# Attention values for two head pairs in one stretch, in every second round

### What does this kernel compute?

```python
def attn(x, W1, b1, W2, b2, Wg, bg, Wo, bo):          # 16 heads of 64
    h = silu(x @ W1.T + b1) @ W2.T + b2
    q, k, v = split(h @ Wg.T + bg, 3)                 # each (b, n, 1024), then by heads
    dots = einsum('bhid,bhjd->bhij', q, k) * 64 ** -0.5
    dots = where(j >= i + 64, -inf, dots)             # token i sees the keys j < i + 64
    out = einsum('bhij,bhjd->bhid', softmax(dots), v)
    return out.transpose(0, 2, 1, 3).reshape(b, n, 1024) @ Wo.T + bo

def ffn(x, w1, b1, w2, b2):
    return gelu(x @ w1 + b1) @ w2 + b2                # 128 -> 512 -> 128

x = x + attn(layernorm(x))
x = x + ffn(layernorm(x))
```

### What does the change do?

Values are computed in odd rounds alone: round u (odd) does the values of pair u-3 into a bank of the ring, and right behind them those of pair u-2 into the values' own bank. The output projections of both follow in the next even round. Transposed probabilities get a second buffer, chosen by the parity of the pair; each row of the probabilities is cut from 1024 to 896 columns to make room. The banks of K and Q change places with the parity of the pair, and one task moves to another round in several places. ScalarE has the exponentials of both sequences ahead of K and Q in odd rounds, with one evacuation of values between them and the other after the transposes; VectorE has the second reciprocals earlier in odd rounds. The number and shape of the matmuls stay the same.

```diff
+T_COLS = 7 * P
...
-        work = sb("work", [P, 12 * 512])
+        work = sb("work", [P, 8 * T_COLS])
...
-        probs = work[:, 0:8 * 512].rearrange("p (r c) -> p r c", r=4)
-        probs_t = work[:, 8 * 512:12 * 512].rearrange("p (h c) -> p h c", h=2)
+        probs = work[:, 0:4 * T_COLS].rearrange("p (r c) -> p r c", r=4)
+        probs_t = work[:, 4 * T_COLS:].rearrange("p (n h c) -> p n h c", n=2, h=2)
...
-        FIRST_V_PS = (pv_ps, o_ps)
+        FIRST_V_PS = (pv_ps,)
...
-        TASKS = {0: (("v", 0, 2), ("v", 0, 3)), 1: (("v", 0, 4), None), 2: (("v", 0, 5), ("tx", 1, 0)),
-                 3: (("v", 0, 6), ("m1", 1, 0)), 4: (("v", 0, 7), None), 5: (("ty", -1, 0), None),
-                 6: (("m2", 1, 0), None), 7: (("v", 1, 0), ("v", 1, 1))}
+        TASKS = {0: (("v", 0, 1), ("v", 0, 2)), 1: (("v", 0, 3), None), 2: (("v", 0, 4), ("tx", 1, 0)),
+                 3: (("v", 0, 5), None), 4: (("v", 0, 6), ("m1", 1, 0)), 5: (("ty", -1, 0), None),
+                 6: (("v", 0, 7), ("m2", 1, 0)), 7: (("v", 1, 0), None)}
         def home(kind, i):
-            return 1 if kind in ("q", "tx", "m1", "ty") or (kind == "v" and i in (1, 3)) else 0
+            return 0 if (kind, i) in (("v", 1), ("v", 4), ("v", 6), ("v", 7)) or kind == "kq"[1 - i % 2] else 1
...
@@ -451,9 +456,11 @@
                     inverse_deviations(it + 1, mv_ready, rstd_step, rstd_ready)
                 if u in F_MOMENTS_AT and last:
                     inverse_deviations(F_MOMENTS_AT.index(u), f_mv, f_rstd_step, f_rstd)
-                if not (first and u < 2):
+                if u % 2 and not (first and u == 1):
+                    values_parts(n - 3, (u - 3) % PAIRS)
+                normalise(n * 2 + 1, 2 * u + 1)
+                if u % 2 and not (first and u == 1):
                     values_parts(n - 2, (u - 2) % PAIRS)
-                normalise(n * 2 + 1, 2 * u + 1)
                 if first and u == 0:
                     wqk_low(2)
                 if first and u == 1:
...
@@ -555,6 +562,8 @@
                 kind, it, i = task
                 if kind == "v":
                     pe.wait_ge(v_ready, it * 8 + i + 1 - V_FIRST)
+                elif kind == "values":
+                    pe.wait_ge(o_f32_ready, it * PAIRS + i + 1)
                 elif kind in "qk":
                     pe.wait_ge({"q": q_ready, "k": k_ready}[kind], it * 8 + i + 1)
                 else:
...
@@ -663,14 +672,14 @@
                 pe.wait_ge(v_ready, it * 8 + p // 4 * 4 + 4 - V_FIRST)
                 if first and p == 0:
                     pe.wait_ge(v_first, V_FIRST)
-                if not (first and p == 0):
-                    pe.wait_ge(o_f32_ready, pair)
+                if ps is pv_ps and not (first and p == 1):
+                    pe.wait_ge(o_f32_ready, pair - passed)
                 for b in range(2):
                     for j in range(2):
                         for hd in (j, 1 - j):
                             head = (2 * p + hd) * HEAD_DIM
                             to = slice(b * SEQ + PV_TO[b][j][0], b * SEQ + PV_TO[b][j][1])
-                            dst, src = pv_ps[hd * HEAD_DIM:(hd + 1) * HEAD_DIM, to], probs_t[:, hd, slice(*PT_KEYS[b][j])]
+                            dst, src = ps[hd * HEAD_DIM:(hd + 1) * HEAD_DIM, to], probs_t[:, p % 2, hd, slice(*PT_KEYS[b][j])]
                             last = pe.matmul(dst, v[:, 2 * b + j, head:head + HEAD_DIM], src,
                                              start=j == 0, stop=j == 1)
                 last.then_inc(pv_done, 1)
...
@@ -748,9 +757,14 @@
                 for b in range(2):
                     scores(it, u, b, first)
-                if not (first and u < 2):
-                    values(*pair_before(it, u, 2), first and u == 2)
+                if u % 2 and not (first and u == 1):
+                    group_of, p = pair_before(it, u, 3)
+                    free(held[0])
+                    held[0] = ("values", group_of, p)
+                    values(group_of, p, first, ring[0])
+                    values(*pair_before(it, u, 2), first, pv_ps, 1)
                 if last and u == PAIRS - 1:
+                    free(held[0])
                     f_transpose_x(1)
                 before, p = pair_before(it, u, 1)
                 if first and u in (0, 1, 3):
...
@@ -763,20 +777,21 @@
                         transposes(before, 2 * p + b, True)
                 if first and u == 0:
                     pe.wait_ge(wv_ready, 1)
-                    for i in range(2):
+                    for i in range(V_FIRST):
                         do(("v", it, i), FIRST_V_PS[i])
-                if first and u == 1:
+                if first and u == 2:
                     pe.wait_ge(wv_ready, 2)
-                if first and u == 3:
+                if first and u == 4:
                     pe.wait_ge(wo_ready, 1)
-                if not (first and u < 3):
-                    out_projection(*pair_before(it, u, 3), first)
+                if u % 2 == 0 and not (first and u < 4):
+                    for n in (4, 3):
+                        out_projection(*pair_before(it, u, n), first)
                 for task in tasks(it, u, first, last):
                     if task:
                         run(task)
             def group(it, first=False, last=False):
-                held = [("k", it, 0), ("q", it, 0)] if first else [("v", it, 0), ("v", it, 1)]
+                held = [("k", it, 0), ("q", it, 0)] if first else [("q", it, 0), ("v", it, 0)]
                 for u in range(PAIRS):
                     unit(it, u, first, last, held)
...
@@ -850,6 +865,7 @@
             f_hidden(0, 0, 0)
             pe.wait_ge(f_xnt, 1)
             f_hidden(0, 0, 1)
+            out_projection(end, PAIRS - 4, False)
             values(end, PAIRS - 2, False)
             out_projection(end, PAIRS - 3, False)
             for b in range(2):
...
@@ -916,15 +932,15 @@
                     act.wait_ge(m2_done, it + 1)
                     identity(h_hi[:, :], ps[:, :], B_2).then_inc(h_hi_ready, 1)
-            def probs_t_out(g, b):
+            def probs_t_out(g, b, p):
                 act.wait_ge(t_done, g * 2 + 1)
-                act.copy(probs_t[:, 0, slice(*PT_COPIED[b])], s_ps[b][0][:, slice(*T_SPAN[b])]).then_inc(pt_ready[0], 1)
-
-            def values_out(pair, p, first):
+                act.copy(probs_t[:, p % 2, 0, slice(*PT_COPIED[b])], s_ps[b][0][:, slice(*T_SPAN[b])]).then_inc(pt_ready[0], 1)
+
+            def values_out(pair, p, first, ps=pv_ps):
                 act.wait_ge(pv_done, pair + 1)
                 if not (first and p == 0):
                     act.wait_ge(o_ready, pair)
-                identity(o_f32[:, :], pv_ps[:, :], B_QKV + 2 * PAIRS + p).then_inc(o_f32_ready, 1)
+                identity(o_f32[:, :], ps[:, :], B_QKV + 2 * PAIRS + p).then_inc(o_f32_ready, 1)
             def projection_out(it):
                 act.wait_ge(om_done, it + 1)
...
@@ -977,19 +993,25 @@
                     evacuate(("k", it, 1))
                     evacuate(("q", it, 1))
                 exponentials(n * 2, 2 * u)
-                if not (first and u < 2):
-                    values_out(n - 2, (u - 2) % PAIRS, first and u == 2)
+                if u % 2:
+                    if not (first and u == 1):
+                        values_out(n - 3, (u - 3) % PAIRS, first, ring[0])
+                    exponentials(n * 2 + 1, 2 * u + 1)
                 if not (last and u == PAIRS - 1 or first and u == 0):
                     evacuate(("k", *pair_after(it, u)))
                     evacuate(("q", *pair_after(it, u)))
                 if last and u == PAIRS - 1:
                     f_xnt_out(1, 1)
-                exponentials(n * 2 + 1, 2 * u + 1, (0,))
+                if u % 2 == 0:
+                    exponentials(n * 2 + 1, 2 * u + 1, (0,))
                 if not (first and u == 0):
-                    probs_t_out(n * 2 - 2, 0)
-                exponentials(n * 2 + 1, 2 * u + 1, (1,))
+                    probs_t_out(n * 2 - 2, 0, u - 1)
+                if u % 2 == 0:
+                    exponentials(n * 2 + 1, 2 * u + 1, (1,))
                 if not (first and u == 0):
-                    probs_t_out(n * 2 - 1, 1)
+                    probs_t_out(n * 2 - 1, 1, u - 1)
+                if u % 2 and not (first and u == 1):
+                    values_out(n - 2, (u - 2) % PAIRS, first, pv_ps)
                 task = tasks(it, u, first, last)[0]
                 if task:
                     evacuate(task)
...
@@ -1208,13 +1230,16 @@
             def unit(it, u, first, last):
                 n = it * PAIRS + u
+                odd_task = None if u % 2 else tasks_before(it, u, first, last)[0]
+                if odd_task and odd_task[0] != "v":
+                    evacuate(odd_task)
                 row_maxima(n * 2, 2 * u, first)
                 if first and u == 0:
                     dve.wait_ge(wq_scaled, 2)
```

(37 more changed lines are left out.)

### What does the profiler show before the change?

How to read it: one execution, slowest core, us unless ns; L and a number is a source line. 1 busy time by engine, 2 the same in 40 slices (tenths; PEclk the granted TensorE clock), 3 DMA queues, 4 the chain that set the end, 5 groups by cost and what they waited for, 6 DMA issues and landing times.

```text
span 1153.2 us, 32969 instructions
## 1 busy us (share of the span) xinstructions
PE 1138.8 (99%) x9553; PEld 937.1 (81%) x9553; DVE 904.1 (78%) x3533; ACT 1018.6 (88%) x3072; POOL 857.9 (74%) x1694
## 2 busy tenths in 40 slices
PE   7899999999999999999999999999999999999998
PEld 6788788888888888888888888888888888877887
DVE  8777777777777777777778778777777777887996
ACT  6789888898988988888989898898889888988997
POOL 6797877878787878778787878787887878784120
PEclk9899999999999999999999999999999999999999
DMA  6200000000000000000000000000000000000112
GB/s 188 56 1 2 1 1 0 0 0 0 0 0 0 0 0 0 0 0 0 0 0 0 0 0 0 0 0 0 0 0 0 0 0 0 1 2 5 42 42 59
DMA packets 13122, 11.58 MB, mean 10 GB/s; under 512 B 672, under 2 KB 10400, under 8 KB 13088
## 3 DMA queue, kind: packets, MB, share of 16 engines
q1 hardware_dynamic: 13088, 11.16, 3.3%
HBM read 6.96 MB, written 4.19 MB: 10 GB/s over the span
## 4 chain that ended last, share of the span: by engine, by line
PE 96%; ACT 2%; DVE 1%; issue 1%; POOL 0%; DVEq 0%; POOLq 0%
PE bank L674 18%; PE bank L641 18%; PE bank L213 15%; PE bank L655 14%; PE bank L214 13%; PE bank L215 13%; PE bank L651 1%; ACT work L891 1%; PE bank L606 1%; PE bank L571 1%; PE bank L682 1%; PE bank L706 1%; POOL work L408 0%; ACT k_hi L882 0%; ACT q_hi L901 0%
## 5 line engine op out<-in xcount | busy, mean ns | idle before, releaser
L891 ACT ACTIVATE work<-work,row_min 128x192 f32<-128x192 f32 (+1 forms) x1024 | 482.1, 473 | 107.1 <-DVE row_min L1114 106.1
L408 POOL TENSOR_SCALAR work<-work,inv_sum 128x256 f32<-128x256 f32 (+2 forms) x1024 | 436.2, 440 | 161.2 <-DVE inv_sum L1123 159.4
L1114 DVE CUSTOM_DVE_ANT_0 work<-bank,mask 128x192 f32<-128x192 f32 (+1 forms) x512 | 169.6, 388 | 126.6 <-PE bank L641 123.6
L674 PE MATMUL bank<-work,v 128*64 128x256 f32 (+1 forms) x2048 | 222.7, 360 | 0.0
L655 PE MATMUL bank<-ident,work 128*128 128x128 f32 x1536 | 203.1, 273 | 1.4 <-DVE row_min L1114 1.4
L891 ACT ACTIVATION_READ_ACCUMULATOR work<-work,row_min 128x1 f32 x1024 | 193.6, 189 | 0.0
L655 PEld LDWEIGHTS bank<-ident,work 128*128 128x128 f32 x1536 | 179.4, 141 | 16.7 <-issue 1.8
L674 PEld LDWEIGHTS bank<-work,v 128*64 128x64 f32 x2048 | 136.1, 137 | 60.1 <-issue 1.0
L418 POOL TENSOR_TENSOR o_lo<-o_f,o_hi 128x512 fp32r<-128x512 f32 x128 | 165.6, 1293 | 10.7
L1114 DVE CUSTOM_DVE_ANT_0 work<-bank,mask_turned 128x192 f32<-128x192 f32 (+1 forms) x512 | 168.7, 386 | 0.0
L641 PE MATMUL bank<-k_hi,q_hi 64*128 64x192 f32 (+1 forms) x1024 | 159.2, 306 | 2.0 <-DVE q_lo L1085 0.7
(11 more groups left out here) (151 smaller groups left out, 2430.9 us busy)
## 6 DMA issues: line engine op xcount, KB each, us to landing
out<-x_all SPq DMA_DIRECT2D x15, 256.0 KB, 2.3
x_all<-in_wgt SPq DMA_DIRECT2D x2, 448.0 KB, 4.3
x_all<-in_wgt SPq DMA_DIRECT2D x2, 256.0 KB, 4.3
late_raw<-in_wot SPq DMA_DIRECT2D x1, 512.0 KB, 6.0
late_raw<-in_fw SPq DMA_DIRECT2D x2, 256.0 KB, 6.5
x_all<-in_x SPq DMA_DIRECT2D x2, 128.0 KB, 2.2
x_all<-in_x SPq DMA_DIRECT2D x1, 256.0 KB, 5.8
out<-x_all SPq DMA_DIRECT2D x2, 128.0 KB, 1.9
```

What stands on the lines that cost most here:

```text
L408: last = pool.tensor_scalar(a, a, scale, 1.0, ALU.mult, ALU.mult)
L674: last = pe.matmul(dst, v[:, 2 * b + j, head:head + HEAD_DIM], src, start=j == 0, stop=j == 1)
L891: last = act.activation(a, a, ACT.Exp, bias=row_min[:, s % 4, n:n + 1], scale=-1.0, accum_out=row_sum[:, s % 4, n:n + 1])
L1114: last = dve.tensor_tensor_reduce(out=probs[:, s % 4, PROBS_OFF[hd][i]:PROBS_OFF[hd][i] + KEYS[i]], in0=s_ps[s % 2][hd][:, M_OFF[i]:M_OFF[ ...
```

### How long did it take before?

| | |
|---|---|
| device time, median of 3 runs | 1154.19 us (1153.73 to 1154.96) |
| profiled execution's own time | 1154.99 us |
| its span in the profile | 1153.2 us |
| TensorE matmul (PE) | 1138.8 us busy, 99% |
| TensorE weight load (PEld) | 937.1 us, 81% |
| ScalarE (ACT) | 1018.6 us, 88% |
| VectorE (DVE) | 904.1 us, 78% |
| GpSimd (POOL) | 857.9 us, 74% |
| chain that ended last | PE 96%, ACT 2%, DVE 1%, issue 1% |

### What did the forecast say?

TensorE was taken to set the pace. Saved transitions of 6.4 us, less 1.5 us for waits in odd rounds, left a gain of 4.9 us and 1149.3 us, 8 times in 10 between 1141 and 1159 us.

### Did it help?

Slower: a run takes 3.0% more time than it did.

The changed kernel takes 1189.61 us (median of 4 runs, 1188.56 to 1190.74) where the kernel before takes 1154.37 us: a ratio of 1.0305, 95% interval 1.029 to 1.032. The forecast was 1149.3 us, between 1141 and 1159.

The account below looks back on a forecast made before the run.

Parts of the forecast that it names:

- the stall in odd rounds: End of odd rounds: second half of the next scores waits 0.1 to 0.3 us where the task is short; 1.5 us in all.
- TensorE sets the pace: Whole kernel: TensorE busy without a gap through the rounds; gain only where one kind of matmul follows another.
- the way to the slow side: Odd rounds: VectorE and ScalarE miss the scores' point by 0.2 us more than saved, 64 times; near 1161 us; slower 0.20.
- the breaks: TensorE's changes of matmul kind: 0.09 us entering values, 0.10 us at the second K matmul behind them; 0.19 us saved.
- just fits: Odd round's end: copies and transpose done about 9.5 us in, second half of next scores needs that buffer near 9.4 us.
- 0.10 us for each double round: Transitions around values: 0.19 us saved less 0.09 us for scores followed by K; 64 double rounds, 6.4 us.
- the first of these, 0.09 us: Scores followed directly by K in double rounds: a new break costing 0.09 us, as from a task to scores.
- a cost of leaving the values: Second K matmul behind values: 0.34 us after the first where the next step is 0.24 us, 0.10 us lost.

### Why was the prediction wrong: the stall in odd rounds was taken for 1.5 us and was 32 us?

**The main cause.** The kernel got 35.2 us slower because in every odd round the next scores wait for VectorE's copy of transposed probabilities, which frees their banks. That copy stands behind the low parts of K and Q, which stand behind ScalarE's evacuations of K and Q, and these now come later: after all eight exponentials, and behind matmuls of K that TensorE starts later. With VectorE's low parts cut from 512 to 64 columns in odd rounds (the others left out), and nothing else altered, the changed kernel took 1157.5 us instead of 1189.6 us; the same cut in the kernel before left it at 1154.3 us, where 1154.9 us was measured without it.

**What was right.** TensorE sets the pace of the kernel before, and the change takes no matmul away. The forecast saw the new chain and named it as the way to the slow side: high part of Q at 7.4 us into an odd round (measured 7.5), copies of probabilities behind it. It put 1161 us on that case. That sum does not fit its words: 0.2 us more than the breaks give back, 64 times, are 12.8 us and 1167 us; 1161 us goes with 0.1 us a round. The measured time lies beyond both.

**The step that failed.** The forecast set the copy against the next scores, found that it "just fits" (copies done at 9.5 us, needed at 9.4 us), and took off 1.5 us for the whole kernel. The measured chain of an odd round, from its scores on, is: high part of K from 6.21 us, low part of K from 6.91, low part of Q from 7.58, the copy from 8.24, next scores at 8.93 us. TensorE has work until 8.5 us, and until 8.2 us in the round whose task is the transposed output, by the lengths of these rounds where the wait is gone. The stretch from the task's start to the next scores grew from 0.80 to 1.21 us where the task is a block of V, and from 0.53 to 1.21 us where it is the transposed output; there are 4 odd rounds in each of 16 groups. The forecast thought only of the second half of the scores, and of 0.1 to 0.3 us in rounds with a short task. The first half, the scores of the first sequence, waited already, and it did so in all of them: the term put at 1.5 us was worth 32.1 us.

**Which part of the change makes the chain long.** Two parts do. One is ScalarE's order: with K and Q evacuated after half of the second exponentials instead of after all of them, and VectorE's second reciprocals back at the end of the round, the changed kernel took 1172.4 us, 17.2 us less, and its odd rounds 8.54 us; in another round of each group a new wait of TensorE, for GpSimd, took back some 0.56 us, about 9 us in all. And the kernel before with nothing but the changed order of ScalarE and VectorE in odd rounds took 1227.2 us in its one run, 72.8 us more. The other is the double stretch of values, 3.18 us instead of 1.66 us ahead of K's matmuls: with the better order ScalarE had to wait for K, whose evacuation could start 5.77 us into the round and not at 4.3 us, and the chain behind it still ended after TensorE's other work. With the low parts cut short in that kernel as well it took 1162.7 us, 9.7 us less again. The two parts are not a sum: the late exponentials fill in part time in which ScalarE would have waited for K in any case, and put off its evacuation only from 5.77 to 6.21 us.

**The gain that was hoped for.** The forecast had 0.10 us for each double round, 6.4 us in all. A saving within the values is there: two pairs of values in one stretch take 3.18 us against two times 1.66 us, about 0.15 us less. But scores followed directly by K bring the same two breaks back. In an even round TensorE's timeline of the changed kernel has

```profile
532.25 0.31 PE L650 MATMUL bank<-k_hi,q_lo 64*128 64x256 f32 x2
532.48 0.50 PE L214 MATMUL bank<-both_hi,w_hi 128*128 128x512 f32 x1
532.82 0.40 PE L215 MATMUL bank<-both_lo,w_hi 128*128 128x512 f32 x1
533.05 0.39 PE L216 MATMUL bank<-both_hi,w_lo 128*128 128x512 f32 x1
```

K starts 0.23 us after the last scores (steady step 0.12 us), and the second K matmul is 0.34 us behind the first (steady step 0.23 us). The forecast booked the first of these, 0.09 us, and took the second for a cost of leaving the values, while it comes with K after either. So what a double round saves there is the 0.15 us within the values, more than the 0.10 us that was booked and for another reason.

It doesn't show in the time, because other stretches of TensorE grew. With the wait nearly taken away by the short low parts, a group of eight rounds takes 63.83 us against 63.77 us before, and the kernel 1157.5 against 1154.9 us. Added up from the starts of the matmuls in one group of each (group 7, which is like the others of the loop), the values take 0.65 us less and the output projections 0.24 us less; the blocks of V take 0.42 us more, the transposed output 0.21 us, the scores and the transposes of probabilities 0.14 us each, K and Q 0.07 us. The 0.21 us are what is left of the wait for the copy: the transposed output takes 0.74 us there, 0.53 us before and 0.53 us with the better order and the short low parts together. Of the other terms it is not shown which are new transitions and which small waits.

The Trainium skill (TensorEngine Tiling (Array Packing), Key Properties) says that changing the tiling mode drains TensorE. The trace agrees that each such change costs time, 0.1 to 0.2 us here. By that rule as well, scores of 64 rows followed by K of 128 rows is a change of mode, so a double round drops from six changes to five. A change of tile is not the whole of it, though. In the kernel before, the output projection follows transposes of the same 128*128 tile, and its second matmul is late too, 0.32 us behind the first where the next step is 0.23 us:

```profile
512.69 0.82 PE L655 MATMUL bank<-ident,work 128*128 128x128 f32 x6
513.26 0.48 PE L213 MATMUL bank<-o_hi,w_hi 128*128 128x512 f32 x1
513.58 0.39 PE L214 MATMUL bank<-o_lo,w_hi 128*128 128x512 f32 x1
513.81 0.40 PE L215 MATMUL bank<-o_hi,w_lo 128*128 128x512 f32 x1
```

**What stays open.** Where the last 2.6 us between 1157.5 us and the kernel before lie is known, but not why. In the profiled executions, whose spans are 3.5 us apart, the first group is 1.9 us shorter, the 14 groups of the loop together 1.3 us longer, the last group up to its last round 1.4 us longer, and the stretch from there to the end 2.5 us longer. That last stretch is just as long in the changed kernel, so about 2.5 us of its 35.2 us are not the wait in odd rounds. An order of TensorE that puts K and Q ahead of the double stretch was not tried.

### What carries over to other kernels?

When work is gathered into every second round, the engine that does it has a long and a short round, and every chain that runs through the other engines inside a round must fit the place where its consumer stands, not the average. Write that chain out with its start times to the first consumer, add the time from the end of one engine's work to the start of the next one's, and compare it with the work of that same round: here 8.93 us of chain against 8.2 to 8.5 us of TensorE work cost 32 us, where the gathered stretches were to save 6 us. And a transition saved must be counted with the one that takes its place: ask what follows what afterwards, and whether the same break comes back.

### What did the runs show of the hardware that was not expected?

- The late second matmul after a change of matmul kind came with the arriving kind in every place looked at, whatever left: the second K matmul is 0.34 us behind the first after values and after scores alike, and the second of the output projection 0.32 us behind the first after transposes, where the steady step is 0.23 us.
- VectorE's instructions can set TensorE's pace by what stands behind them in VectorE's order: shorter low parts let a copy start 0.53 us earlier in the round, and this moved the kernel by 32.1 us where TensorE waited for that copy. The same cut gave 0.6 us, within the measurement's uncertainty, where TensorE did not wait.
